# A decoder layer with a routed mixture of experts: the router's selection, one-hots, ranks and positions for two tiles at once every second step, and the scatters of a tile one step later

## The chip, the cores and the metric

The kernel runs on one core of one Trainium2 chip. The metric is device microseconds (us) of one execution, the lower the better. The engines are named as in the profile: PE is TensorE's matmul, PEld its weight load, DVE is VectorE, ACT is ScalarE, POOL is GpSimd, SP is SyncE, which here only issues DMAs.

## The reference

One decoder layer over 64 sequences of 64 tokens (4096 tokens, 256 wide): a self attention over the 16 heads of each token, a cross attention to a context with quantised projections, each with a residual and a layer norm, and a mixture of 16 experts. The part that the change touches is the router:

```python
scores = jax.nn.softmax(xt @ Wg.T, axis=-1)
sg = scores.reshape(T, G, E // G)              # 4 groups of 4 experts
gidx = jax.lax.top_k(sg.max(axis=-1), TOPK_G)[1]
gmask = jax.nn.one_hot(gidx, G).sum(axis=1) > 0
masked = jnp.where(gmask[:, :, None], sg, -jnp.inf).reshape(T, E)
topi = jax.lax.top_k(masked, TOPK)[1]          # 4 experts of each token
```

The output is the token's four expert results weighted by the scores, plus a shared expert and the residual, and a last layer norm.

## The kernel before, in words

The 4096 tokens are 32 tiles of 128. The first half of the program is a software pipeline written out in full: step i of `steps` handles tile i (self products), i-1 (self attention, keys and values), i-2 (cross query, scores, softmax), i-3 (cross mix, projection, layer norm), i-4 (router logits and selection, shared expert's gate) and i-5 (positions, shared expert's output, scatter). Every engine has its own `emit`, whose order of instructions is fixed; engines meet on semaphores.

On DVE, `emit` runs in each step: three of the four head sums (`self_scores`, L1149), then `woven` (which takes one instruction from each stage in turn) over `cross_query` (`q_sb`, L1210), `positions` (L1351 to L1365) and `router_max` (L1257); `shared_out` (`base`, L1342); the last head sum; `woven` over self softmax and mix (L1155 to L1180, its end is `attn`) and `cross_mix` (`c_inv` L1229 to `o_round` L1144); and last `woven` over `cross_softmax` (L1218, L1221), `router` (L1269 to L1323), the self residual, norm and quantisation (L1189 to L1144) with the shared gate (L1331, L1335), and `cross_resid` (L1245 to L1252).

`router` is a chain of 15 groups of DVE instructions of one tile: the softmax's division, the maximum of each group, the two best groups (`v.max`, `v.max_index`), a mask, the four best experts (again `v.max`, `v.max_index`), then one-hots (`onehot`, L1318) and their sum (`member`, L1323). In the next step PE's `ranks` (L581) multiplies `member` with a triangle and with ones, and `positions` turns the counts into the row of the sorted list that each token goes to. POOL's `scatter` (L980) then sends the tile's rows there with four indirect DMAs of 128 rows; ahead of it in POOL's order is `self_products` (L972), behind it are the inverse square roots of the two layer norms (L959, L961, L996), `x1_bp` (L1001) and three copies of the selection into the row (L1005 to L1007), which wait for `top_idx`.

PE's order in a step: transposed cross probabilities, keys and values, transposed inputs, the shared expert's output, the query product (`ps_b`, L571), `ranks`, the logits, the cross mix (L543), the query transposed, cross scores (L558), the shared expert's up product (L589), then the transposition of `attn` (L565 on `ps_a`), output product (L651), projection (L571 on `ps_c`), up product, and the next tile's query and key product (L472).

After step 36 the DVE turns the counts into a list of 144 tiles of sorted rows; SP fills the ends of the experts' lists (L425), waits for all scatters (`sent`, L428) and begins to load sorted tiles (L439). The second half of the program is the pass of those tiles through their experts, and a last layer norm.

Of the kernel before, what the change touches and what calls it, by code (L numbers as in the profile page):

```python
# [88 lines left out]
def decoder(nc, a, out):  # L89
    with ExitStack() as ctx:  # L90
# [112 lines left out]
        e_exp = sb("e_exp", [P, EXPERTS])  # L203
        e_sum = sb("e_sum", [P, 1])
        e_inv = sb("e_inv", [P, 1])
        score = sb("score", [P, EXPERTS])
        g_max = sb("g_max", [P, 8])
        g_top = sb("g_top", [P, 8])
        g_idx = sb("g_idx", [P, 8], U32)
        g_idx_f = sb("g_idx_f", [P, 2])  # L210
        g_one = sb("g_one", [P, GROUPS])
        g_pen = sb("g_pen", [P, GROUPS])
        e_in = sb("e_in", [P, EXPERTS])
        e_masked = sb("e_masked", [P, EXPERTS])
        top = sb("top", [P, 8])
        top_idx = sb("top_idx", [P, 8], U32)
# [6 lines left out]
        row_of = sb("row_of", [P, EXPERTS])  # L223
# [68 lines left out]
        g_sel = ps_own[:, 16:16 + GROUPS]  # L292
        pos_f = ps_own[:, 20:20 + TOPK]
        iota_own = ps_own[:, 24:24 + EXPERTS]
        onehot = ps_own[:, 40:168].rearrange("p (s k e) -> p s k e", s=2, k=TOPK)
        row_at = ps_own[:, 168:232].rearrange("p (k e) -> p k e", k=TOPK)
# [33 lines left out]
        def live(i, lag):  # L330

            return i is None or 0 <= i - lag < TILES

# [129 lines left out]
        def _(pe):  # L463
# [112 lines left out]
            def ranks(t):  # L576

                pe.wait_ge(S["member_ready"], t.n + 1)
# [3 lines left out]
                last.then_inc(S["rank_mm"], 1)  # L582
# [18 lines left out]
            def emit(t, i):  # L601
# [16 lines left out]
                if live(i, 5):  # L618
                    ranks(e)
# [23 lines left out]
                if live(i, 3):  # L643

                    free(pe, S["exp_route"], c.n)
                    free(pe, S["rank_read"], c.n - 1)
                    transposed(ps_c, o_round, S["oint_ready"], S["oint_t_mm"], c)
# [78 lines left out]
            pe.wait_ge(S["pos_ready"], TILES)  # L726
# [17 lines left out]
        def _(act):  # L744
# [53 lines left out]
            def emit(t, i):  # L798
# [24 lines left out]
                if live(i, 4):  # L823
                    act.wait_ge(S["negmax_ready"], d.n + 1)
                    activate(e_exp[:], ps_c[:, 0:EXPERTS], ACT.Exp, bias=neg_max[:], accum_out=e_sum[:])\
                        .then_inc(S["exp_route"], 1)
# [75 lines left out]
        def _(pool):  # L902
# [73 lines left out]
            def scatter(t):  # L976
                alone(pool, S["pos_ready"], t.n + 1, S["pool_waited"])
                alone(pool, S["routed"], t.n + 1, S["pool_waited"])
                for j in range(TOPK):
                    g.indirect_dma_start(out=sorted_dram, out_offset=bass.IndirectOffsetOnAxis(ap=pos[:, t.ring, j:j + 1], axis=0),  # L980
                                         in_=x2[:, t.ring], in_offset=None).then_inc(sent[t.ring], 16)

            def emit(t, i):
                a_, c, d, e = t.later(-1), t.later(-3), t.later(-4), t.later(-5)
                if live(i, 0):
                    self_products(t)
                if live(i, 5):
                    scatter(e)
# [13 lines left out]
                if live(i, 4):  # L1002

                    alone(pool, S["topidx_ready"], d.n + 1, S["pool_waited"])
                    g.tensor_copy(x2[:, d.ring, DIM:DIM + TOPK], top_idx[:, 0:TOPK])  # L1005
                    g.tensor_copy(x2[:, d.ring, DIM + TOPK:DIM + 2 * TOPK], top[:, 0:TOPK])
                    g.tensor_copy(x2[:, d.ring, DIM + 2 * TOPK:], token_row[:, bass.ds(d.n, 1), :].rearrange("p a k -> p (a k)"))\  # L1007
                        .then_inc(S["routed"], 1)
# [45 lines left out]
        def _(dve):  # L1054
# [207 lines left out]
            by_group = score[:].rearrange("p (g e) -> p g e", e=per)  # L1262

            def router(t):

                n = t.n + 1
                step, at = S["route_step"], t.n * 13
                dve.wait_ge(S["exp_route"], n)
# [3 lines left out]
                v.tensor_scalar(score[:], e_exp[:], e_inv[:], None, ALU.mult).then_inc(step, 1)  # L1272
                yield
                dve.wait_ge(step, at + 2)
                v.tensor_reduce(g_max[:, 0:GROUPS], by_group, axis=X, op=ALU.max).then_inc(step, 1)
# [8 lines left out]
                dve.wait_ge(step, at + 5)  # L1284
                v.tensor_copy(g_idx_f[:], g_idx[:, 0:2]).then_inc(step, 1)
                yield
                dve.wait_ge(step, at + 6)
                v.tensor_scalar(g_one[:], iota_e[:, 0:GROUPS], g_idx_f[:, 0:1], None, ALU.is_equal)\
                    .then_inc(step, 1)
                yield  # L1290
                dve.wait_ge(step, at + 7)
                v.scalar_tensor_tensor(g_sel, iota_e[:, 0:GROUPS], g_idx_f[:, 1:2], g_one[:], ALU.is_equal, ALU.add)\
                    .then_inc(step, 1)
                yield
                dve.wait_ge(step, at + 8)

                v.tensor_scalar(g_pen[:], g_sel, 1.0, None, ALU.subtract).then_inc(step, 1)
                yield
                v.tensor_tensor(e_in[:].rearrange("p (g e) -> p g e", e=per), by_group,
                                g_sel.unsqueeze(2).broadcast_to([P, GROUPS, per]), ALU.mult)\  # L1300
                    .then_inc(step, 1)
                yield
                dve.wait_ge(step, at + 10)
                free(dve, S["routed"], t.n)
                v.tensor_tensor(e_masked[:].rearrange("p (g e) -> p g e", e=per),
                                e_in[:].rearrange("p (g e) -> p g e", e=per),
                                g_pen[:].unsqueeze(2).broadcast_to([P, GROUPS, per]), ALU.add)\
                    .then_inc(step, 1)
                yield
                alone(dve, step, at + 11, S["dve_waited"])  # L1310
                v.max(top[:], e_masked[:]).then_inc(step, 1)
                yield
                alone(dve, step, at + 12, S["dve_waited"])
                v.max_index(top_idx[:], top[:], e_masked[:]).then_inc(S["topidx_ready"], 1)
                yield
                dve.wait_ge(S["topidx_ready"], n)
                wide = [P, TOPK, EXPERTS]
                v.tensor_tensor(onehot[:, t.slot], iota_own.unsqueeze(1).broadcast_to(wide),  # L1318
                                top_idx[:, 0:TOPK].unsqueeze(2).broadcast_to(wide), ALU.is_equal).then_inc(step, 1)
                yield  # L1320
                dve.wait_ge(step, at + 13)
                with nc.allow_low_precision(reason="sums of at most four zeros and ones"):
                    v.tensor_reduce(member[:, t.slot], onehot[:, t.slot].rearrange("p k e -> p e k"), axis=X, op=ALU.add)\  # L1323
                        .then_inc(S["member_ready"], 1)
                yield
# [18 lines left out]
            def positions(t, i):  # L1344
                n = t.n + 1
                if live(i, 4):
                    dve.wait_ge(S["logit_mm"], t.n + 2)
                step, at = S["pos_step"], t.n * 3
                dve.wait_ge(S["rank_mm"], n)
                free(dve, S["rank_read"], t.n)  # L1350
                v.tensor_tensor(row_of[:], ps_c[:, EXPERTS:2 * EXPERTS], next_row[:, t.slot], ALU.add).then_inc(step, 1)  # L1351
                v.tensor_tensor(next_row[:, 1 - t.slot], ps_c[:, 2 * EXPERTS:3 * EXPERTS], next_row[:, t.slot], ALU.add)\
                    .then_inc(S["rank_read"], 1)
                yield
                dve.wait_ge(step, at + 1)
                wide = [P, TOPK, EXPERTS]
                v.tensor_tensor(row_at, onehot[:, t.slot], row_of[:].unsqueeze(1).broadcast_to(wide), ALU.mult)\
                    .then_inc(step, 1)
                yield
                dve.wait_ge(step, at + 2)  # L1360
                v.tensor_reduce(pos_f, row_at, axis=X, op=ALU.add).then_inc(step, 1)
                yield
                dve.wait_ge(step, at + 3)
                free(dve, sent[t.ring], t.lap * (16 * TOPK))
                v.tensor_copy(pos[:, t.ring], pos_f).then_inc(S["pos_ready"], 1)  # L1365
                yield

            def emit(t, i):
# [22 lines left out]
                def those(*stages):  # L1391
                    woven(*(stage(tile) for stage, tile, lag in stages if live(i, lag)))
# [10 lines left out]
                those((cross_softmax, b, 2), (router, d, 4), (self_out_then_gate, a_, 1), (cross_out, c, 3))  # L1403
# [14 lines left out]
            dve.wait_ge(S["rank_read"], TILES)  # L1418
# [18 lines left out]
            dve.wait_ge(S["rank_mm"], TILES + 1)  # L1437
# [130 lines left out]
```

## Time and profile before

| what | value |
|---|---|
| median of 3 runs | 1084.5 us (1082.24 to 1087.4) |
| the profiled execution, its own time | 1084.26 us |
| its span, first to last instruction | 1082.4 us |
| busy in the span | PE 911.2, PEld 698.3, DVE 773.6, ACT 534.3, POOL 671.6 us |
| granted TensorE clock, mean | 0.945 of full speed |
| instructions of DVE, POOL | 2809, 794 |

Busy shares are means over stages with different limits, so the stages are to be read one by one. In a timeline a line gives start, duration and, in brackets, how long the engine had been idle before it and what ended that. Lines in order may overlap: the next instruction of an engine can start before the one ahead has ended.

### The profile page before, as it was taken

What the parts mean: (1) busy time and instruction counts of PE and PEld (TensorE: products, weight loads), DVE (VectorE), ACT (ScalarE), POOL (GpSimd) and SP (SyncE); (2) the same over time, 40 slices, a digit from 0 to 9 for tenths busy, and PEclk for the clock granted to TensorE, in tenths of its full rate; (3) what the DMA queues carried; (4) which work ended last, traced back from release to release, by engine and by line L of the source; (5) the groups of instructions that cost most, each with busy time, mean ns of one, the idle gap of its engine ahead of it and who ended that gap; (6) DMA issues with size and microseconds to landing.
All of it is one profiled execution on the core that took longest, in us unless ns stands there. A gap on an engine that the chain in (4) does not pass through costs nothing. (4 is left out here: it accounts for less than half of the span.)

```text
span 1082.4 us, 25279 instructions
## 1 busy us (share of the span) xinstructions
PE 911.2 (84%) x6554; PEld 698.3 (65%) x6585; DVE 773.6 (71%) x2809; ACT 534.3 (49%) x1313; POOL 671.6 (62%) x794
## 2 busy tenths in 40 slices
PE   3689939999999999999998645999999999999910
PEld 1367727777777777777777544777777777777700
DVE  5579749898999999898989742555565555655554
ACT  0357737777777777777777611222222222222214
POOL 4655727787877777787875431656656565656643
PEclk9899969999999999999999966999999999999965
DMA  3042742212212121212151123666666666566577
GB/s 113 25 167 77 213 115 71 71 59 62 66 56 79 47 76 51 71 56 66 61 215 67 46 96 96 105 107 104 106 104 104 105 103 108 103 105 105 93 213 272
DMA packets 84598, 107.16 MB, mean 99 GB/s; under 512 B 10215, under 2 KB 74314, under 8 KB 84171
## 3 DMA queue, kind: packets, MB, share of 16 engines
q1 hardware_dynamic: 56339, 65.60, 20.2%
q0 software_dynamic: 26880, 36.32, 18.8%
q10 hardware_dynamic: 1296, 4.19, 1.0%
q8 instruction: 43, 0.70, 0.3%
q14 instruction: 40, 0.33, 0.1%
HBM read 52.57 MB, written 53.51 MB: 98 GB/s over the span
## 5 line engine op out<-in xcount | busy, mean ns | idle before, releaser
L1024 POOL DMA_INDIRECT sum_rows<-prod,sum_row x144 | 223.4, 1551 | 168.5 <-DVE sum_row L1461 122.9
L972 POOL TENSOR_TENSOR prod<-qk 128x256 f32<-128x256 f32 (+3 forms) x128 | 192.8, 1538 | 15.5 <-ACT qk L748 15.5
L980 POOL DMA_INDIRECT sorted_rows<-x,pos x128 | 132.3, 1033 | 55.4 <-issue 34.9
L719 PE MATMUL ps_a<-w,c_prob_t 88*128 x576 | 148.3, 379 | 0.7 <-DVE c_prob_t L1453 0.7
L719 PEld LDWEIGHTS ps_a<-w,c_prob_t 88*128 88x128 f32 x576 | 108.6, 189 | 39.8 <-issue 5.2
L748 ACT ACTIVATE k_blk<-ps_kv 128x256 f32<-128x256 f32 x144 | 55.3, 384 | 138.7 <-PE ps_kv L680 138.6
L1149 DVE TENSOR_REDUCE ps_qkv<-prod 128x16 f32<-128x256 f32 (+3 forms) x128 | 98.7, 817 | 11.4 <-POOL prod L972 11.4
L710 PE MATMUL ps_qkv<-w,k_blk 128*128 x288 | 99.8, 469 | 0.0
L710 PE MATMUL ps_score<-w,k_blk 128*128 x288 | 97.7, 462 | 0.0
L774 ACT ACTIVATE k_blk<-ps_kv,k_bias_blk,k_scale_blk 128x128 f32<-128x128 f32 x256 | 95.4, 454 | 0.1
L1470 DVE TENSOR_SCALAR prod<-ps_a,hit_gate 128x256 f32<-128x256 f32 x144 | 69.7, 484 | 33.3 <-PE ps_a L719 31.9
L680 PE MATMUL ps_kv<-ident,k_blk 128*128 128x128 f32 x288 | 57.7, 282 | 18.8 <-DMA k_blk<-sorted_rows 16.7
L1447 DVE TENSOR_TENSOR k_blk<-k_blk,ps_qkv 128x176 f32<-128x176 f32 x72 | 24.4, 338 | 64.4 <-ACT k_blk L860 64.4
L589 PEld LDWEIGHTS ps_b<-x_t,ws 128*128 128x128 f32 x512 | 62.3, 199 | 12.0 <-issue 11.9
L589 PE MATMUL ps_b<-x_t,ws 128*128 128x128 f32 x512 | 68.5, 289 | 0.0
L472 PE MATMUL ps_qkv<-wqkv,xt_in 128*128 128x512 f32 x128 | 65.8, 639 | 2.6 <-DVE ps_qkv L1122 1.8
L680 PEld LDWEIGHTS ps_kv<-ident,k_blk 128*128 128x128 f32 x288 | 36.6, 143 | 43.2 <-issue 32.8
L1453 DVE COPY c_prob_t<-ps_c 88x256 f32<-88x256 f32 x144 | 59.6, 414 | 4.7 <-PE ps_c L688 4.0
L959 POOL TENSOR_TENSOR veps<-mv,eps 128x1 f32<-128x1 f32 x64 | 11.7, 184 | 81.1 <-DVE mv L1195 81.0
L860 ACT ACTIVATE k_blk<-ps_qkv 128x176 f32<-128x176 f32 x72 | 22.8, 317 | 78.9 <-PE ps_qkv L710 78.9
L1447 DVE TENSOR_TENSOR k_blk<-k_blk,ps_score 128x176 f32<-128x176 f32 x72 | 24.3, 338 | 51.4 <-ACT k_blk L860 51.3
L710 PEld LDWEIGHTS ps_qkv<-w,k_blk 128*128 128x128 f32 x288 | 49.6, 192 | 17.3 <-issue 0.5
(227 smaller groups left out, 2170.3 us busy)
## 6 DMA issues: line engine op xcount, KB each, us to landing
k_blk<-sorted_rows SPq DMA_DIRECT2D x144, 133.0 KB, 2.1
w<-in_w SPq DMA_DIRECT2D x3, 2816.0 KB
w<-sum_rows SPq DMA_DIRECT2D x14, 512.0 KB, 6.4
sum_rows<-zeros SPq DMA_DIRECT2D x8, 528.0 KB, 4.6
xt_in<-in_x_t SPq DMA_DIRECT2D x32, 128.0 KB, 2.5
ctx_in<-in_ctx_t SPq DMA_DIRECT2D x32, 128.0 KB
x_in<-in_x SPq DMA_DIRECT2D x32, 128.0 KB, 2.2
sum_rows<-base SPq DMA_DIRECT2D x32, 128.0 KB, 2.6
```

What stands on the lines that cost most here:

```text
L472: mm(ps_qk, xt_in[:, t.slot, k], wqkv[:, k, 0:2 * DIM], start=(k == 0), stop=False)
L589: last = mm(bank[0:width, (w * len(columns) + j) * P:(w * len(columns) + j + 1) * P], ws13[:, k, w * SHARED + at:w * SHARED + at + width], ...
L680: last = nc.tensor.transpose(ps_kv[:, k * P:(k + 1) * P], row_in[:, c % RING, k * P:(k + 1) * P], ident[:])
L710: last = mm(up[:, 0:SHARED], row_t[:, c % 2, k], w13[:, k, bass.ds(e * SHARED, SHARED)], start=(k == 0), stop=(k == KC - 1))
L719: last = mm(ps_a[:, 0:DIM], hidden_t[0:HALF, (c - 1) % 2, j], w2[:, j, bass.ds(e_before * DIM, DIM)], start=(j == 0), stop=(j == 1))
L774: last = activate(k_blk[:, t.slot, k, h], ps_kv[:, k * P:(k + 1) * P], ACT.Identity, bias=k_bias_blk[:, k, h:h + 1], scale=k_scale_blk[:, ...
L972: last = g.tensor_tensor(products(t, r), q[:, 4 * r:4 * r + 4].unsqueeze(2).broadcast_to(shape), k[:, 0:m].unsqueeze(1).broadcast_to(shape ...
L980: g.indirect_dma_start(out=sorted_dram, out_offset=bass.IndirectOffsetOnAxis(ap=pos[:, t.ring, j:j + 1], axis=0), in_=x2[:, t.ring], in_of ...
L1024: g.indirect_dma_start(out=sum_dram[c % SUMS], out_offset=bass.IndirectOffsetOnAxis(ap=sum_row[:, k:k + 1], axis=0), in_=down[:, k], in_of ...
L1149: last = v.tensor_reduce(raw[:, 4 * r:4 * r + 4, 0:4 * (r + 1)], products(t, r), axis=X, op=ALU.add)
L1453: v.tensor_copy(hidden_t[0:rows, c % 2, 0:chunks].rearrange("p j n -> p (j n)"), ps_c[0:rows, 0:chunks * P]).then_inc(S[pre + "_h_t_sb"], 1)
L1470: v.tensor_scalar(down[:, c % RING], ps_a[:, 0:DIM], hit_gate[:, c % 2:c % 2 + 1], None, ALU.mult)\
```

## The change

The selection buffers (`e_exp` to `top_idx`, `row_of`) get a second tile's slot. ACT still writes `e_exp` tile by tile. `router` runs only in steps in which tile i-4 is the second of a pair (i odd from 5 on), over both tiles: the elementwise instructions and sums are twice as wide, `v.max` and `v.max_index` stand twice; the group mask is one comparison over both winners and a sum in place of two scalar comparisons. The one-hots and `member` leave `router` for `members`, at the head of the next step's DVE program. `ranks` (five matmuls where two tiles had four) and `positions` run in that step, i even, for the pair. POOL's copies run once for a pair, after the router. `scatter` sends tile i-6 in step i, and in the last step, 36, tiles 30 and 31. Waits count pairs where they counted tiles.

```diff
             def ranks(t):
+                first, second, total = (ps_c[:, k * EXPERTS:(k + 1) * EXPERTS] for k in (1, 2, 3))
+                pe.wait_ge(S["member_ready"], t.n // 2 + 1)
                 free(pe, S["exp_route"], t.n + 1)
-                for k, left in enumerate((before, ones_b)):
-                    last = mm(ps_c[:, (k + 1) * EXPERTS:(k + 2) * EXPERTS], left[:], member[:, t.slot], start=True, stop=True)
+                mm(first, before[:], member[:, 0], start=True, stop=True)
+                mm(second, before[:], member[:, 1], start=True, stop=False)
+                mm(second, ones_b[:], member[:, 0], start=False, stop=True)
+                mm(total, ones_b[:], member[:, 0], start=True, stop=False)
+                mm(total, ones_b[:], member[:, 1], start=False, stop=True).then_inc(S["rank_mm"], 1)
...
-                if live(i, 5):
-                    scatter(e)
+                if live(i, 6):
+                    scatter(f)
+                if i == LAST - 1:
+                    scatter(t.later(-5))
...
-                if live(i, 4):
-                    alone(pool, S["topidx_ready"], d.n + 1, S["pool_waited"])
+                if second_of_pair(i, 4):
+                    two = slice(d.ring - 1, d.ring + 1)
+                    alone(pool, S["topidx_ready"], d.n // 2 + 1, S["pool_waited"])
...
                 alone(dve, step, at + 3, S["dve_waited"])
-                v.max(g_top[:], g_max[:]).then_inc(step, 1)
-                yield
-                alone(dve, step, at + 4, S["dve_waited"])
-                v.max_index(g_idx[:], g_top[:], g_max[:]).then_inc(step, 1)
+                v.max(g_top[:, 0], g_max[:, 0]).then_inc(step, 1)
+                v.max(g_top[:, 1], g_max[:, 1]).then_inc(step, 1)
+                yield
+                alone(dve, step, at + 5, S["dve_waited"])
+                v.max_index(g_idx[:, 0], g_top[:, 0], g_max[:, 0]).then_inc(step, 1)
+                v.max_index(g_idx[:, 1], g_top[:, 1], g_max[:, 1]).then_inc(step, 1)
...
-                v.tensor_scalar(g_one[:], iota_e[:, 0:GROUPS], g_idx_f[:, 0:1], None, ALU.is_equal)
-                v.scalar_tensor_tensor(g_sel, iota_e[:, 0:GROUPS], g_idx_f[:, 1:2], g_one[:], ALU.is_equal, ALU.add)
+                v.tensor_tensor(g_hit, iota_e[:, 0:GROUPS].unsqueeze(1).unsqueeze(1).broadcast_to(pairs),
+                                g_idx_f[:].unsqueeze(3).broadcast_to(pairs), ALU.is_equal).then_inc(step, 1)
+                v.tensor_reduce(g_sel, g_hit.rearrange("p s k g -> p s g k"), axis=X, op=ALU.add).then_inc(step, 1)
...
+                v.max(top[:, 0], e_masked[:, 0]).then_inc(step, 1)
+                v.max(top[:, 1], e_masked[:, 1]).then_inc(step, 1)
+                yield
+                alone(dve, step, at + 15, S["dve_waited"])
+                v.max_index(top_idx[:, 0], top[:, 0], e_masked[:, 0])
+                v.max_index(top_idx[:, 1], top[:, 1], e_masked[:, 1]).then_inc(S["topidx_ready"], 1)
+                yield
+            wide = [P, 2, TOPK, EXPERTS]
+            def members(t):
+                n, step, at = t.n // 2 + 1, S["pos_step"], t.n // 2 * 4
                 dve.wait_ge(S["topidx_ready"], n)
+                free(dve, S["rank_mm"], n - 1)
+                v.tensor_tensor(onehot, iota_own.unsqueeze(1).unsqueeze(1).broadcast_to(wide),
+                                top_idx[:, :, 0:TOPK].unsqueeze(3).broadcast_to(wide), ALU.is_equal).then_inc(step, 1)
+                dve.wait_ge(step, at + 1)
+                    v.tensor_reduce(member[:], onehot.rearrange("p s k e -> p s e k"), axis=X, op=ALU.add)
...
+                if second_of_pair(i, 5):
+                    members(e)
                 if live(i, 1):
                     dve.wait_ge(S["qk_prod"], a_.n + 1)
                     self_scores(a_, range(QUADS - 1))
-                those((cross_query, b, 2), (lambda t: positions(t, i), e, 5), (router_max, d, 4))
+                those((cross_query, b, 2), (lambda t: positions(t, i), e, 5 if second_of_pair(i, 5) else None), (router_max, d, 4))
...
-                those((cross_softmax, b, 2), (router, d, 4), (self_out_then_gate, a_, 1), (cross_out, c, 3))
+                those((cross_softmax, b, 2), (router, d, 4 if second_of_pair(i, 4) else None), (self_out_then_gate, a_, 1), (cross_out, c, 3))
```

## Rows read from the trace of the kernel before

**Rows 1.** Busy by stretch: length, engines' busy us (instructions), PEclk, DMA share, GB/s.
```profile
0.00:172.03 172.03, 119.18 (x965) 87.02 (x973) 116.02 (x348) 82.46 (x204) 95.43 (x141) 0.91 0.36 113
172.03:590.83 418.80, 387.03 (x3593) 309.48 (x3617) 380.98 (x1370) 310.15 (x744) 311.49 (x431) 1.00 0.23 75
...
657.67:1082.40 424.73, 368.69 (x1728) 271.20 (x1728) 241.66 (x937) 117.66 (x320) 241.55 (x180) 0.93 0.62 121
```

**Rows 2.** Who waited for whom, PE, 172.03 to 590.83: us, times, longest.
```profile
PE ps_a L565 <- DVE attn L1180: 24.0, 24, 1.1
```

**Rows 3.** Timeline of DVE in one cycle: start us, duration us, instruction.
```profile
317.22 0.41 DVE L1202 TENSOR_SCALAR x<-resid,mv,rstd 128x256 f32<-128x256 f32 x1 [0.57 <-POOL rstd L961]
...
319.83 0.16 DVE L1305 TENSOR_TENSOR e_masked<-e_in,g_pen 128x16 f32<-128x16 f32 x1
...
320.46 0.09 DVE L1314 MATCH_VALUE_LOAD top_idx<-top,e_masked 128x8 f32 x1
...
320.74 0.23 DVE L1318 TENSOR_TENSOR ps_qkv<-ps_qkv,top_idx 128x64 f32<-128x64 f32 x1
...
321.15 1.87 DVE L1149 TENSOR_REDUCE ps_qkv<-prod 128x16 f32<-128x256 f32 x3
322.93 0.47 DVE L1210 SCALAR_TENSOR_TENSOR q_sb<-ps_b,x_scale,row_bc 128x256 f32<-128x256 f32 x1
323.32 0.16 DVE L1351 TENSOR_TENSOR row_of<-ps_c,next_row 128x16 f32<-128x16 f32 x1
...
324.16 0.42 DVE L1342 TENSOR_TENSOR base<-ps_a,x 128x256 f32<-128x256 f32 x1
...
325.90 0.25 DVE L1229 RECIPROCAL c_inv<-ps_qkv 128x16 f32<-128x16 f32 x1
...
328.76 0.42 DVE L1180 TENSOR_TENSOR attn<-v_sum,prob_sum 128x256 f32<-128x256 f32 x1
```

**Rows 4.** Timeline of PE in the same cycle.
```profile
324.61 0.66 PE L543 MATMUL ps_qkv<-v_blk,c_prob_t 128*64 128x34 f32 x16
...
329.32 0.41 PE L565 MATMUL ps_a<-ident,attn 128*128 128x128 f32 x2 [1.00 <-DVE attn L1180]
```

**Rows 5.** Timeline of ACT in the same cycle.
```profile
325.38 1.14 ACT L748 ACTIVATE v_blk<-ps_kv 64x128 f32<-64x128 f32 x4 [0.20 <-PE ps_qkv L543]
327.20 0.42 ACT L822 ACTIVATE prob<-shifted 128x256 f32<-128x256 f32 x1 [0.69 <-DVE shifted L1162]
```

**Rows 6.** Groups of instructions, whole span: busy us, mean ns, idle before.
```profile
L1162 DVE TENSOR_TENSOR shifted<-ps_qkv,row_max 128x256 f32<-128x256 f32 x32 | 13.3, 414 | 0.1
...
L1318 DVE TENSOR_TENSOR ps_qkv<-ps_qkv,top_idx 128x64 f32<-128x64 f32 x32 | 7.4, 232 | 1.2 <-DVE top_idx L1314 0.2
...
L1311 DVE MAX8 top<-e_masked 128x8 f32<-128x16 f32 x32 | 5.7, 178 | 4.7
...
L581 PE MATMUL ps_c<-member,before 128*128 128x16 bf16 x32 | 5.5, 173 | 0.0
...
L1279 DVE MAX8 g_top<-g_max 128x8 f32<-128x8 f32 x32 | 4.9, 153 | 0.1
```

**Rows 7.** Busy by stretch, as in rows 1, of the long pause in step 7.
```profile
132.00:148.00 16.00, 3.90 (x50) 3.03 (x49) 0.00 (x0) 1.56 (x6) 6.83 (x6) 0.75 0.66 170
```

**Rows 8.** Timeline of PE in step 35, and busy by stretch there.
```profile
625.24 2.90 PE L598 MATMUL ps_a<-ws,sh_hidden 128*128 128x256 f32 x6 [0.85 <-DVE sh_hidden L1335]
```
```profile
625.00:630.00 5.00, 4.76 (x17) 4.07 (x18) 0.94 (x8) 1.91 (x5) 0.00 (x0) 0.50 0.00 0
630.00:635.00 5.00, 4.35 (x21) 4.00 (x20) 3.94 (x21) 1.77 (x3) 3.14 (x4) 0.50 0.25 81
```

**Rows 9.** Timelines of POOL and SP after the last step.
```profile
642.37 0.96 POOL L980 DMA_INDIRECT sorted_rows<-x,pos  x1 [0.30 <-issue]
```
```profile
639.43 17.19 SPq L425 DMA_DIRECT2D sorted_rows<-zeros  x16
```

**Rows 10.** Timeline of PE: the output product after the pause, and in the cycle above.
```profile
154.37 2.07 PE L651 MATMUL ps_a<-wout,attn_t 128*128 128x256 f32 x4
```
```profile
330.21 1.13 PE L651 MATMUL ps_a<-wout,attn_t 128*128 128x256 f32 x4 [0.26 <-ACT attn_t L748]
```

More of the change, by code:

```diff
@@ L202, in decoder @@
         neg_max = sb("neg_max", [P, 1])
[L203 to L216, printed above, removed]
+        e_exp = sb("e_exp", [P, 2, EXPERTS])
+        e_sum = sb("e_sum", [P, 2])
+        e_inv = sb("e_inv", [P, 2])
+        score = sb("score", [P, 2, EXPERTS])
+        g_max = sb("g_max", [P, 2, 8])
+        g_top = sb("g_top", [P, 2, 8])
+        g_idx = sb("g_idx", [P, 2, 8], U32)
+        g_idx_f = sb("g_idx_f", [P, 2, 2])
+        g_pen = sb("g_pen", [P, 2, GROUPS])
+        e_in = sb("e_in", [P, 2, EXPERTS])
+        e_masked = sb("e_masked", [P, 2, EXPERTS])
+        top = sb("top", [P, 2, 8])
+        top_idx = sb("top_idx", [P, 2, 8], U32)
         token_row = sb("token_row", [P, TILES, 2])
@@ L222, in decoder @@
         next_row = sb("next_row", [P, 2, EXPERTS])
[L223 removed]
+        row_of = sb("row_of", [P, 2, EXPERTS])
         pos = sb("pos", [P, RING, TOPK], U32)
@@ L1261, in _ @@
             per = EXPERTS // GROUPS
-            by_group = score[:].rearrange("p (g e) -> p g e", e=per)
+            by_group = score[:].rearrange("p s (g e) -> p s g e", e=per)
             def router(t):
-                n = t.n + 1
-                step, at = S["route_step"], t.n * 13
-                dve.wait_ge(S["exp_route"], n)
+                n, at = t.n // 2 + 1, t.n // 2 * 15
+                step = S["route_step"]
+                groups, experts = [P, 2, GROUPS, per], [P, 2, EXPERTS]
+                dve.wait_ge(S["exp_route"], t.n + 1)
                 v.reciprocal(e_inv[:], e_sum[:]).then_inc(step, 1)
@@ L1271, in router @@
                 dve.wait_ge(step, at + 1)
-                v.tensor_scalar(score[:], e_exp[:], e_inv[:], None, ALU.mult).then_inc(step, 1)
+                v.tensor_tensor(score[:], e_exp[:], e_inv[:].unsqueeze(2).broadcast_to(experts), ALU.mult).then_inc(step, 1)
                 yield
                 dve.wait_ge(step, at + 2)
-                v.tensor_reduce(g_max[:, 0:GROUPS], by_group, axis=X, op=ALU.max).then_inc(step, 1)
+                v.tensor_reduce(g_max[:, :, 0:GROUPS], by_group, axis=X, op=ALU.max).then_inc(step, 1)
@@ L1297, in router @@
+                yield
+                dve.wait_ge(step, at + 9)
+                v.tensor_reduce(g_sel, g_hit.rearrange("p s k g -> p s g k"), axis=X, op=ALU.add).then_inc(step, 1)
+                yield
+                dve.wait_ge(step, at + 10)
                 v.tensor_scalar(g_pen[:], g_sel, 1.0, None, ALU.subtract).then_inc(step, 1)
                 yield
-                v.tensor_tensor(e_in[:].rearrange("p (g e) -> p g e", e=per), by_group,
-                                g_sel.unsqueeze(2).broadcast_to([P, GROUPS, per]), ALU.mult)\
-                    .then_inc(step, 1)
+                v.tensor_tensor(e_in[:].rearrange("p s (g e) -> p s g e", e=per), by_group,
+                                g_sel.unsqueeze(3).broadcast_to(groups), ALU.mult).then_inc(step, 1)
@@ L1302, in router @@
                 yield
[L1303 to L1308, printed above, removed]
+                dve.wait_ge(step, at + 12)
+                free(dve, S["routed"], n - 1)
@@ L1309, in router @@
+                v.tensor_tensor(e_masked[:].rearrange("p s (g e) -> p s g e", e=per),
+                                e_in[:].rearrange("p s (g e) -> p s g e", e=per),
+                                g_pen[:].unsqueeze(3).broadcast_to(groups), ALU.add).then_inc(step, 1)
                 yield
-                alone(dve, step, at + 11, S["dve_waited"])
-                v.max(top[:], e_masked[:]).then_inc(step, 1)
+                alone(dve, step, at + 13, S["dve_waited"])
+                v.max(top[:, 0], e_masked[:, 0]).then_inc(step, 1)
@@ L1344, in positions @@
             def positions(t, i):
-                n = t.n + 1
+                k, two = t.n // 2, slice(t.ring - 1, t.ring + 1)
+                step, at = S["pos_step"], k * 4
                 if live(i, 4):
                     dve.wait_ge(S["logit_mm"], t.n + 2)
[L1348 to L1352, printed above, removed]
+                dve.wait_ge(S["rank_mm"], k + 1)
+                free(dve, S["rank_read"], k)
+                v.tensor_tensor(row_of[:], ps_c[:, EXPERTS:3 * EXPERTS].rearrange("p (s e) -> p s e", s=2),
+                                next_row[:, k % 2].unsqueeze(1).broadcast_to([P, 2, EXPERTS]), ALU.add).then_inc(step, 1)
+                v.tensor_tensor(next_row[:, 1 - k % 2], ps_c[:, 3 * EXPERTS:4 * EXPERTS], next_row[:, k % 2], ALU.add)\
                     .then_inc(S["rank_read"], 1)
                 yield
[L1355 to L1359, printed above, removed]
                 dve.wait_ge(step, at + 2)
-                v.tensor_reduce(pos_f, row_at, axis=X, op=ALU.add).then_inc(step, 1)
+                v.tensor_tensor(onehot, onehot, row_of[:].unsqueeze(2).broadcast_to(wide), ALU.mult).then_inc(step, 1)
                 yield
                 dve.wait_ge(step, at + 3)
-                free(dve, sent[t.ring], t.lap * (16 * TOPK))
-                v.tensor_copy(pos[:, t.ring], pos_f).then_inc(S["pos_ready"], 1)
+                v.tensor_reduce(pos_f, onehot, axis=X, op=ALU.add).then_inc(step, 1)
+                yield
+                dve.wait_ge(step, at + 4)
+                for ring in (t.ring - 1, t.ring):
+                    free(dve, sent[ring], t.lap * (16 * TOPK))
+                v.tensor_copy(pos[:, two], pos_f).then_inc(S["pos_ready"], 1)
                 yield
@@ L1391, in those @@
                 def those(*stages):
-                    woven(*(stage(tile) for stage, tile, lag in stages if live(i, lag)))
+                    woven(*(stage(tile) for stage, tile, lag in stages if lag is not None and live(i, lag)))
+                if second_of_pair(i, 5):
+                    members(e)
                 if live(i, 1):
```

58 lines of the change are left out of this document (21 added, 37 removed).

## The prediction

> **What bounds the kernel now.** I read the busy time by stretch first [rows 1]. The program falls into a start with one long pause (to 172.0 us), 24 equal cycles (172.03 to 590.83, 418.8 / 24 = 17.45 us each), the end of the pipeline, and the expert pass (424.7 us), which contains no instruction that the change touches. In the 24 cycles PE is busy 387 of 418.8 us and DVE 381: neither can be called the bound from shares alone, so I read next who waited for whom. PE's main wait is for DVE's `attn`: 24.0 us in 24 waits, 1.0 per cycle [rows 2]. That 1.0 us per cycle is all that a faster DVE can give back before PE is without a pause there. The timelines of one cycle then show how the two are tied together. DVE waits 0.57 us for POOL's `rstd` and otherwise runs its program almost without a gap; `attn` begins at 328.76 and ends at 329.18 [rows 3], and PE's transposition starts at 329.32 [rows 4]. So the engines meet once per step, and a step that DVE makes shorter cannot lend its gain to the next one beyond that meeting point.
>
> I count a cycle from one transposition of `attn` to the next. After the change there are two kinds. From an even step to the following odd one ("light"), DVE has neither router, one-hots nor positions. From an odd step to an even one ("heavy"), it has all of them, for two tiles.
>
> **The light cycle.** Removed from DVE's order are, among others, everything from `e_masked` to the head sums, 321.15 - 319.83 = 1.32 us, and the positions between `row_of` and `base`, 324.16 - 323.32 = 0.84 less 0.08 for `router_max`, which stays: 0.76 [rows 3]. The router's earlier instructions stand between dependent instructions of the other stages, so their removal leaves mostly gaps; I count nothing for them. That is 2.1 us off DVE's work, but not off the cycle. `c_inv`, now at 325.90, needs PE's cross mix, which ends at 324.61 + 0.66 = 325.27 [rows 3, 4]. PE comes to that point without a wait on DVE, so it comes no sooner. DVE then waits there, `c_inv` starts near 325.30 instead of 325.90, and what follows it up to `attn` is unchanged: **0.60 us saved**. ACT gives nearly the same limit: its copy of the values ends at 325.38 + 1.14 = 326.52, and `prob` behind it, now at 327.20, can gain 0.68 at most [rows 5]. So the upper end is 0.68; for the lower I take 0.40, if the semaphore and the in-order weave around `c_inv` cost the 0.20 that ACT shows after the same matmuls [rows 5].
>
> **The heavy cycle.** Nothing leaves it, and it gets the second tile's share:
> - A second `v.max` over groups, ahead of the self norm's statistics. One lasts 0.153 [rows 6], but an independent instruction starts before its forerunner ends: `row_of` at 323.32 while `q_sb` runs to 323.40 [rows 3], 0.08 early. So 0.07, at most 0.15. The second `v.max_index` over groups falls in the 0.57 us wait for `rstd`: nothing. If that cover were gone it would cost the 0.28 below.
> - Wider elementwise work. 64 elements take 232 ns, 256 take 414 [rows 6]: 0.95 ns for each element more. `e_in` and `e_masked` with 16 more: 0.03. `onehot` and `member` with 64 more, 0.06 each: 0.12. `row_of`, the product, the sum and the cast in positions: 0.14. The lower end for all three is nothing, if width is free; the upper adds 0.12.
> - A second `v.max` over experts: 0.178 less 0.08 is 0.10, at most 0.18 [rows 6]. A second pair of match load and `v.max_index`: 320.74 - 320.46 = 0.28 with its wait [rows 3], I take 0.25, and 0.17 as the lower end, the index search alone.
> - The mask's two instructions are swapped for two of other forms, hidden between the dependent steps of the self quantisation: nothing; 0.1 if not.
>
> The sum is 0.07 + 0.03 + 0.12 + 0.14 + 0.10 + 0.25 = **0.71 us lost**, between 0.34 and 1.02. The Trainium skill, "VectorE: DVE Perf Modes", section "The DRAIN you can't avoid", has a next instruction wait until the pipeline has emptied, but lets one that is not held start earlier. By the first half of that rule both second `v.max` would cost their full length, and the sum would be 0.16 higher per pair; the trace shows the second half for neighbours that don't depend on each other, by the 0.08 above.
>
> **Per pair** this is 0.71 - 0.60 = +0.11 us, and 12 pairs give **+1.3** (0.34 - 0.68 to 1.02 - 0.40: -4.1 to +7.4).
>
> **What is hidden.** `ranks` has five matmuls for a pair; each lasts 0.17 [rows 6], so at most 0.5 more in a heavy cycle, where PE waits over 1.0 for `attn` [rows 2]. `q_sb` comes later there by all that stands ahead of it, and PE with it: the same wait covers it. The new waits of `members` (`topidx_ready`, and `rank_mm` of the pair before) are met by DVE's own forerunner and by a matmul two steps old; queued behind them is the whole of DVE's step, so they count as dependences only. On POOL the copies' wait for `top_idx` is gone in every second step and `self_products` starts earlier, but none of the rows of a cycle has DVE waiting for it. Each scatter moves behind one more `self_products`, and POOL's inverse square roots still come after it; with positions known a step sooner for the second tile, its four DMAs wait less. Their place in the last step is another matter: eight instead of four must follow the last positions. The last DMA starts at 642.37, and four more at 1.27 us (0.96 and a 0.30 gap) end near 648.4. SP issues its 16 fills until 639.43 + 17.19 = 656.62 [rows 9] before it needs them: 8 us of cover, and without it 5.1 us lost.
>
> **The rest of the pipeline.** The first heavy cycle after the pause: +0.7 (0.3 to 1.0). The pause itself, 132 to 148 us, has DVE at 0.00 busy while 170 GB/s move [rows 7]; `base` waits for a store behind the expert weights. One tile's scatters (4 x 128 rows of 1064 bytes, 0.54 MB) leave that time: at most 0.54 / 0.170 = 3.2 us, nothing if the store's own queue decides. I take -1.0, nearer to nothing since it is one queue's order that holds the store. At the end, step 34 has no router, so PE's 0.85 us wait for the shared gate [rows 8] goes: -0.9. PE runs there at a granted clock of 0.50 (1.2 GHz) for 9.1 busy us; were the clock kept at 2.4 GHz by the shorter gap, 4.5 us would go, and +0.5 is the other end, the wider members and positions.
>
> **Sum.** The profiled execution took 1084.26 us, 1.86 beyond its span and 0.24 under the median of 1084.5. 1084.26 + 1.3 + 0.7 - 1.0 - 0.9 = **1084.4 us**. About 0.5%, 5.4 us, is what a measurement of this kernel can tell from no change; so I forecast none. The terms alone reach from 1079 to 1092, since the ends of all hardly meet.
>
> **Rivals.**
> 1. *Slower: the second instructions don't overlap.* Place: the heavy cycle's chain of `v.max` and `v.max_index` and the four double-wide instructions. Price 1.02 a pair, with the light cycle giving only 0.40: 0.62 x 12 + 1.0 - 1.9 = +6.5, 1091 us. It decides from a net of 0.45 us a pair (5.4 / 12). For it: these instructions carry waits, and a dependent one starts after its forerunner. Against it: the overlap in rows 3. Chance 0.18.
> 2. *Slower: PE's clock falls in the heavy cycle,* whose wait for `attn` grows from 1.0 to 1.7 us. After the 17 us pause the output product took 2.07 us, in a cycle 1.13 [rows 10]; 0.94 x 12 = 11, 1096 us. Against it: with 1.0 us waits the clock stays at 1.00 for 24 cycles [rows 1]. Chance 0.07.
> 3. *Faster at the edges.* The pause and the end give their full 3.2 and 4.5, pairs cancel: 1084.3 + 0.7 - 7.7 = 1077 us. For it: the clock of 0.50 follows a gap that gets shorter. Chance 0.15.
> 4. *Faster: DVE's instruction count decides.* If light cycles could lend their slack to heavy ones, DVE would be relieved until PE's whole wait is gone: 1084.4 - 24 = 1060 us. Against it: one `attn` per step ties both engines, and PE's own order holds `c_inv`. Chance 0.08. The Trainium skill, same page, "Rules for kernel authors", advises for chained instructions to cut their number and not their semaphores; by that advice this rival would be the expected case.
>
> **How the numbers follow.** The forecast's case has 0.52, all of it counted as no change. Faster by over 0.5%: rivals 3 and 4, 0.23. Slower: rivals 1 and 2, 0.25. The range leaves out rival 4 and rival 2 (0.15 together): from 1077 (rival 3) to 1093 (rival 1 with its own spread).
>
> **What would show it.** Right: cycles alternate, near 16.85 and 18.15 us; in the light one DVE waits for PE at `q_sb` or `c_inv` and PE's wait for `attn` is about 0.4; in the heavy one that wait is about 1.7; DVE's busy time falls by over 1 us per step and the time stays. The loads of sorted rows start where SP's fills end. Wrong: equal cycles, a light cycle under 16.4, a heavy one over 18.5, PE's clock under 1.00 between 172 and 590 us, or SP waiting for `sent`.

## The result and the profile after

The changed kernel took 1092.76 us (median of 20 runs, 1088.82 to 1099.82) beside 1087.38 us (20 runs) of the kernel before in the same comparison: a ratio of 1.0051 [1.0034, 1.0068]. In a second set of runs the same two kernels stood at 1089.28 and 1087.92 us, 1.0014 [0.9992, 1.0036]. So it is slower by up to 0.7%, clear of no change in the first set and not in the second. The profiled execution took 1092.69 us, its span is 1090.8 us: 8.4 more than the span before. (The medians lie 5.4 apart; the profiled execution before was 3.1 under its median.)

The busy time by stretch of the 24 cycles and of three single ones, as in [rows 1]:

```profile
174.31:600.96 426.65, 394.91 (x3628) 314.81 (x3628) 364.25 (x1177) 311.26 (x744) 302.52 (x394) 0.98 0.22 73
...
317.23:335.77 18.54, 17.65 (x149) 14.24 (x149) 13.97 (x36) 13.30 (x33) 14.22 (x17) 0.91 0.24 75
335.77:353.88 18.11, 16.28 (x154) 12.96 (x154) 16.57 (x64) 12.74 (x32) 11.27 (x17) 1.00 0.14 45
353.88:370.53 16.65, 15.84 (x149) 12.77 (x149) 13.71 (x36) 12.93 (x32) 13.38 (x17) 1.00 0.23 73
```

DVE has 364.25 us of work where it had 380.98, and 193 instructions fewer; the stretch is 426.65 us long where it was 418.80. A heavy cycle (64 DVE instructions) lasts 18.11 and a light one (36) 16.65: the alternation that was forecast. But the second row is a light cycle too (the same 36 instructions) and lasts 18.54, at a mean granted clock of 0.91. Of the twelve light cycles seven take 16.64 to 16.66, and five take 18.30 to 18.54, each at 0.91. Those five cost 8.8 us more than five of the others; without them the stretch would be 0.9 us shorter than before.

PE's timeline over a heavy cycle's end and the start of the long light one, and ahead of it the same instructions after a light cycle:

```profile
295.30 0.66 PE L546 MATMUL ps_qkv<-v_blk,c_prob_t 128*64 128x34 f32 x16
...
299.41 0.41 PE L568 MATMUL ps_a<-ident,attn 128*128 128x128 f32 x2 [0.40 <-DVE attn L1188]
...
301.37 1.03 PE L574 MATMUL ps_c<-wp_t,oint_t 128*128 128x256 f32 x4
...
317.79 0.41 PE L568 MATMUL ps_a<-ident,attn 128*128 128x128 f32 x2 [1.41 <-DVE attn L1188]
...
318.67 1.16 PE L657 MATMUL ps_a<-wout,attn_t 128*128 128x256 f32 x4 [0.26 <-ACT attn_t L754]
319.64 0.41 PE L658 MATMUL ps_a<-bias,ones_b 128*128 128x256 bf16 x1
319.83 1.91 PE L574 MATMUL ps_c<-wp_t,oint_t 128*128 128x256 f32 x4
...
354.44 0.41 PE L568 MATMUL ps_a<-ident,attn 128*128 128x128 f32 x2 [1.42 <-DVE attn L1188]
```

The reader is to see three things. PE waits 0.40 us for `attn` after a light cycle and 1.41 after a heavy one (0.4 and 1.7 were forecast). After the wait of 1.41 the projection (L574) takes 1.91 us instead of 1.03: PE runs at 1.2 instead of 2.4 GHz there. And the last row has a wait of the same length, after which the clock stayed at 1.00 (it opens the cycle of 16.65 above): the wait makes a fall possible, it does not decide it.

Why a fall costs its whole length in a light cycle is read from DVE, first in a light cycle at full clock, then in the long one:

```profile
293.62 0.48 DVE L1218 SCALAR_TENSOR_TENSOR q_sb<-ps_b,x_scale,row_bc 128x256 f32<-128x256 f32 x1 [1.27 <-PE ps_b L574]
296.01 0.26 DVE L1237 RECIPROCAL c_inv<-ps_qkv 128x16 f32<-128x16 f32 x1
...
298.84 0.42 DVE L1188 TENSOR_TENSOR attn<-v_sum,prob_sum 128x256 f32<-128x256 f32 x1
...
321.79 0.48 DVE L1253 SCALAR_TENSOR_TENSOR resid<-ps_c,o_scale,x_bp 128x256 f32<-128x256 f32 x1 [1.21 <-PE ps_c L574]
...
330.31 0.48 DVE L1218 SCALAR_TENSOR_TENSOR q_sb<-ps_b,x_scale,row_bc 128x256 f32<-128x256 f32 x1 [1.94 <-PE ps_b L574]
```

DVE waits for PE, so what PE loses moves `attn`. Before, its one wait for PE in a cycle was 0.3 us at `resid`:

```profile
DVE resid L1245 <- PE ps_c L571: 7.5, 24, 0.3
```

In a light cycle it is now 1.27 at `q_sb` alone, and 1.21 and 1.94 where PE is slow.

The rest of the 8.4 us: step 8 begins 2.6 us later (`attn` at 174.31 instead of 171.70; [rows 1] counts from the instruction behind it, at 172.03), the stretch takes 7.85 more, from there to SP's loads 67.6 us pass instead of 67.2, and the expert pass, which the change doesn't touch, is 2.5 us shorter. The first of these is no work of the change: a second execution of the changed kernel reached step 8 at 172.00 instead of 174.31, with the same instructions, and a clock of 1.00 instead of 0.82 between 60 and 80 us.

### The profile page after: what moved, and what is told of

It is laid out like the page before. It is cut to its first block, busy times and chain, and to the rows that moved or that the text cites. A ratio compares the mean times of both kernels' runs of the same rounds, so it can differ in the third digit from the quotient of the medians.

```text
span 1090.8 us, 24910 instructions
## 1 busy us (share of the span) xinstructions
PE 916.9 (84%) x6600; PEld 703.5 (64%) x6601; DVE 748.8 (69%) x2553; ACT 535.7 (49%) x1313; POOL 660.7 (61%) x746
## 4 chain that ended last, share of the span: by engine, by line
PE 58%; DVE 22%; DMA 6%; issue 6%; ACT 3%; POOL 3%; SPq 2%; DVEq 0%; ACTq 0%; POOLq 0%
PE ps_a L725 11%; PE ps_qkv L716 8%; PE ps_score L716 8%; PE ps_a L657 4%; PE ps_c L574 3%; DVE ps_qkv L1157 3%; PE ps_kv L686 3%; PE ps_qkv L475 3%; PE ps_c L694 3%; PE ps_a L604 2%; DMA sum_rows<-base 2%; DMA out_rows<-k_blk 2%; PE ps_qkv L546 2%; PE ps_kv L497 1%; PE ps_a L568 1%
## 5 line engine op out<-in xcount | busy, mean ns | idle before, releaser
L978 POOL TENSOR_TENSOR prod<-qk 128x256 f32<-128x256 f32 (+3 forms) x128 | 192.8, 1538 | 16.6 <-ACT qk L754 16.1
L986 POOL DMA_INDIRECT sorted_rows<-x,pos x128 | 127.3, 995 | 48.4 <-issue 36.2
L595 PEld LDWEIGHTS ps_b<-x_t,ws 128*128 128x128 f32 x512 | 59.6, 191 | 12.0 <-issue 11.9
L595 PE MATMUL ps_b<-x_t,ws 128*128 128x128 f32 x512 | 65.6, 281 | 0.0
L866 ACT ACTIVATE k_blk<-ps_score 128x176 f32<-128x176 f32 x72 | 22.9, 317 | 75.8 <-PE ps_score L716 75.8
```

The costliest lines, as they stand in the source:

```text
L595: last = mm(bank[0:width, (w * len(columns) + j) * P:(w * len(columns) + j + 1) * P], ws13[:, k, w * SHARED + at:w * SHARED + at + width], ...
L978: last = g.tensor_tensor(products(t, r), q[:, 4 * r:4 * r + 4].unsqueeze(2).broadcast_to(shape), k[:, 0:m].unsqueeze(1).broadcast_to(shape ...
```

## The experiments

Theory: the pairing itself gains a little, and the longer wait after a heavy cycle lets PE's clock fall in the light cycle, which is PE's. Rivals: the wider and doubled instructions cost more than counted; POOL's moved scatters disturb; executions simply differ. The first four kernels share one set of runs of the kernel before (1087.92 us), the others another (1086.02 us).

**The changed kernel again.**

> The changed kernel once more, to have it beside the others. In its first profile the undisturbed cycles measure 18.12 (heavy) and 16.65 us (light), a pair 34.77 against 34.91 before; 5 of 12 light cycles take 18.3 to 18.5 us with a granted clock of 0.91. Clock theory: again 3 to 6 long light cycles, each with half clock right after a heavy cycle's wait for attn, 1090 to 1096 us. Schedule theory (the second instructions cost): the number of long light cycles varies freely and the time stays near 1092.

Ratio 1.0014 [0.9992, 1.0036]; span 1091.2 us, the 24 cycles 426.17. Again five light cycles of 18.30 to 18.35 and seven of 16.65, though not all at the same steps. One heavy cycle shows 0.91 too and takes 18.37; there the clock fell behind a wait of PE of 0.43 us for `q_sb`, in the middle of the cycle. The stretch repeats, the total less well, since other stretches vary by some microseconds too.

**PE kept busy in the heavy cycle's wait.**

```diff
                     free(pe, S["sh_down_sb"], a_.n - 3)
+                    if second_of_pair(i, 5):
+                        for _ in range(10):
+                            nc.tensor.transpose(ps_a[:, 2 * P:3 * P], ident[:], ident[:])
                     transposed(ps_a, attn, S["attn_ready"], S["attn_t_mm"], a_)
```

> The changed kernel with ten 128x128 transpositions of the identity into an unused part of ps_a, which nobody reads, ahead of attn's transposition in each even step: PE works through the heavy cycle's wait of 1.4 us and computes nothing more of use. Clock theory: all light cycles at 16.65, the granted clock 1.00 through the 24 cycles, about 5 x 1.7 = 8 us less than the changed kernel, 1084 or so. Schedule theory: no gain; heavy cycles stay at 18.1 or get longer by what the ten exceed the wait, within 2 us of the changed kernel.

1086.69 us, ratio 0.9991 [0.9972, 1.0009]. The 24 cycles, and a light and a heavy one:

```profile
175.89:593.02 417.13, 399.14 (x3739) 319.69 (x3738) 362.87 (x1177) 310.16 (x744) 301.73 (x394) 1.00 0.22 75
315.04:331.63 16.59, 16.08 (x151) 12.77 (x149) 13.65 (x37) 12.90 (x32) 13.30 (x17) 1.00 0.24 74
331.63:349.76 18.13, 17.32 (x166) 14.01 (x164) 16.59 (x64) 12.98 (x32) 12.19 (x18) 1.00 0.16 54
```

All twelve light cycles take 16.58 to 16.60 at a clock of 1.00: useless work on PE shortens the stretch by 9.0 us. That settles the clock as the cause there. It also isolates the pairing: 417.13 against 418.80 before, 1.7 us gained. The medians of this set moved less, from 1089.28 to 1086.69, 2.6 us where about 8 were expected. The profiled execution without the fill, 1093.0, is the second longest of its twelve, so a usual one may lose less to the clock; the cycles of the others are not on record. (The profiled execution with the fill came to step 8 at 175.89 and so shows less of the 9.0 us in its span of 1085.0.)

**The same in the kernel before,** seven such transpositions in each step from 5 on.

> The kernel before with seven such transpositions in each step from 5 on, in its wait of 1.0 us. Clock theory: its clock stays at 1.00 in the 24 cycles anyway, so the same time within 3 us; cycles 17.45. If the kernel before loses its slower runs (up to 1097) this way, its own clock is part of the comparison.

Ratio 0.9985 [0.9966, 1.0004]; the 24 cycles take 419.38 us at a clock of 1.00, where they had 418.80. The fill gives nothing where the clock doesn't fall, so it is not a gain of its own.

**The kernel before with a longer wait.** In every even step DVE first sums 672 zeros into a scratch column.

```diff
+                if live(i, 5) and i % 2 == 0:
+                    v.tensor_reduce(waste[:], zeros[:, 0:672], axis=X, op=ALU.max)
```

> The kernel before with one sum over 672 columns on DVE (about 0.7 us, read by nobody) at the head of each even step from 6 on: every second wait of PE for attn grows from 1.0 to 1.7, with no part of the change. Clock theory: besides 0.7 us in 13 cycles (9 us), some of the following cycles run at half clock after attn and take 1 us or more longer, so 12 to 18 us over the kernel before. Schedule theory: 9 us over it and no cycle but the delayed ones longer than 17.45.

Ratio 1.0134 [1.011, 1.0159], the 24 cycles 429.14 us. Two of its cycles:

```profile
334.16:352.39 18.23, 16.93 (x146) 13.10 (x147) 16.64 (x60) 12.96 (x32) 13.87 (x19) 0.91 0.21 68
352.39:369.91 17.52, 16.77 (x159) 13.49 (x157) 15.88 (x58) 12.96 (x32) 12.23 (x18) 1.00 0.18 55
```

The clock falls here too (0.91 in four of the 24), but the cycle with the fall is no longer than its neighbours at 1.00 (18.21; one of the four takes 18.57), and the one behind it has 0.07 more than the usual 17.45 (0.06 to 0.17 in the four). PE's timeline in the first of the two:

```profile
347.18 0.59 PE L480 MATMUL ps_b<-wv_sum,xt_in 128*128 128x16 f32 x4 [0.48 <-DVE q_sb L1212]
...
348.73 1.98 PE L559 MATMUL ps_score<-k_blk,q_t 64*64 64x256 f32 x16
...
353.05 0.38 PE L566 MATMUL ps_a<-ident,attn 128*128 128x128 f32 x2
```

PE's longer wait did not come as planned: the delay gives it a new wait of 0.48 us for `q_sb` and one of 1.26 for `attn`, not one of 1.7. And the fall lies behind the first (the cross scores take 1.98 us instead of 1.09), as in the other three, behind 0.47, 0.47 and 0.81. The wait for `attn` is then gone from the last row: PE's slow work fills time in which it would have waited for DVE. A fall of the clock is thus not enough: its price depends on which engine bounds the cycle in which it lands. The total, 14.0 us over before, lies in the 12 to 18 that the clock theory gave, but not for its reason: the stretch is 10.3 longer, and twelve delays of 0.76 make 9.1 of that.

**A third instruction of each kind.** On top of the fill, each router gets one more `v.max` and one more `v.max_index` over experts, to tiles that nobody reads.

```diff
                 v.max(top[:, 0], e_masked[:, 0]).then_inc(step, 1)
+                v.max(top_x[:], e_masked[:, 1])
...
                 v.max_index(top_idx[:, 0], top[:, 0], e_masked[:, 0])
+                v.max_index(idx_x[:], top[:, 0], e_masked[:, 0])
```

> The changed kernel with the ten idle transpositions, and in each router a third v.max over experts and a third match load with v.max_index, to tiles that nobody reads. This prices the second instructions by one more of the same: by the prediction's terms (0.10 for v.max, 0.25 for the pair) the heavy cycle goes from 18.11 to 18.46 and the light one stays at 16.59; if they don't overlap (0.18 and 0.31 or more) to 18.60 or over; if an independent one starts ahead of its forerunner's end throughout (0.09 and 0.17) to 18.37. 24 cycles 420 to 424 us.

One execution, 1094.64 us. Where the clock holds, heavy cycles take 18.31 to 18.36 (one 18.67), cycle for cycle 0.22 more than with the fill alone (18.09 to 18.15). DVE's timeline:

```profile
341.56 0.18 DVE L1325 MAX8 top<-e_masked 128x8 f32<-128x16 f32 x1
341.66 0.16 DVE L1326 MAX8 top_x<-e_masked 128x8 f32<-128x16 f32 x1
341.73 0.16 DVE L1327 MAX8 top<-e_masked 128x8 f32<-128x16 f32 x1
...
342.11 0.17 DVE L1330 FIND_INDEX8 top_idx<-top,e_masked 128x8 uint32<-128x16 f32 x1
342.20 0.07 DVE L1331 MATCH_VALUE_LOAD idx_x<-top,e_masked 128x8 f32 x1
342.26 0.17 DVE L1331 FIND_INDEX8 idx_x<-top,e_masked 128x8 uint32<-128x16 f32 x1
342.34 0.07 DVE L1332 MATCH_VALUE_LOAD top_idx<-top,e_masked 128x8 f32 x1
```

Starts are 0.07 to 0.10 apart for `v.max` (which itself takes 0.16 to 0.18) and 0.14 from the second load to the third. Independent neighbours overlap throughout, so the rival that they would not is refuted; the lowest of the three expected values (18.37) was the right one. The clock fell in spite of the fill: two heavy cycles show 0.91 (and the last of the 24, as in the kernel before), and the light ones behind the two took 17.63 and 17.69. Those two falls lie behind waits of 0.64 and 0.57 us for `q_sb`, which the fill doesn't cover.

**The scatters of a pair together.** On top of the fill, both tiles are sent in the even step in which their positions are made.

```diff
-                if live(i, 6):
-                    scatter(f)
-                if i == LAST - 1:
-                    scatter(t.later(-5))
+                if second_of_pair(i, 5):
+                    scatter(f)
+                    scatter(t.later(-5))
```

> The changed kernel with the ten idle transpositions in even steps (full clock in the 24 cycles, 417.1 us) and its scatters undone the other way: both tiles of a pair in the even step in which their positions are made, eight DMAs there and none in the odd step. POOL then has 4 x 1.27 = 5.1 us more ahead of its inverse square roots in even steps, and 5.1 less in odd ones. If POOL's slack (busy 300 of 417 us) covers that, the cycles stay at 18.1 and 16.6 and the time within 0.3%; if not, DVE's wait for rstd grows from 0.7 us in one of the two cycles and the pair by 1 to 4 us, 12 to 48 us in all.

1127.2 us, ratio 1.0379 [1.0326, 1.0432]. POOL in an even step, eight sends in a row ahead of `rstd`:

```profile
324.67 1.07 POOL L989 DMA_INDIRECT sorted_rows<-x,pos  x1 [0.17 <-issue]
326.04 0.97 POOL L989 DMA_INDIRECT sorted_rows<-x,pos  x1 [0.30 <-issue]
...
333.64 0.96 POOL L989 DMA_INDIRECT sorted_rows<-x,pos  x1 [0.30 <-issue]
...
334.90 0.57 POOL L970 TENSOR_TENSOR rstd<-veps,neg_half 128x1 f32<-128x1 f32 x1
```

Light cycles grow from 16.59 to 19.10 (three to 20.5 to 20.8, at a clock of 0.92), heavy ones stay at 18.1. The waits of that kernel have DVE wait 54.8 us for `rstd` in 24 waits, up to 4.4 us. So the scatter one step later is what makes the pairing bearable: it keeps four sends in each step, and POOL's slack doesn't cover eight.

**The pair's one-hots, ranks and positions in the other cycle.** `members`, `ranks` and `positions` run one step later, in odd steps (the last pair in step 36), the scatters one step later still (30 and 31 after 29 in the last); the router stays. The waits that count steps follow.

```diff
+        def due(i):
+            if i == LAST - 1:
+                return Tile(0, TILES - 1)
+            return Tile(0, i - 6) if second_of_pair(i, 6) else None
...
-                if second_of_pair(i, 5):
-                    ranks(e)
+                if due(i):
+                    ranks(due(i))
...
-                if second_of_pair(i, 5):
-                    members(e)
+                pair = due(i)
+                if pair:
+                    members(pair)
...
-                those((cross_query, b, 2), (lambda t: positions(t, i), e, 5 if second_of_pair(i, 5) else None), (router_max, d, 4))
+                those((cross_query, b, 2), (lambda t: positions(pair, i), e, 5 if pair else None), (router_max, d, 4))
```

> The changed kernel with the one-hots, members, ranks and positions of a pair one step later (odd steps, the last pair in step 36), and the scatters of a tile one step later still. The router stays in the odd steps. So DVE's 0.55 us of one-hots and members and about 0.92 us of positions leave the cycle from an odd to an even step (18.13 us at full clock) and enter the other, where DVE waits for PE (16.6 us). Theory (both engines meet at attn in each step, so the larger of DVE's and PE's work in each single cycle counts): odd to even 16.6 to 16.9, even to odd 16.7 to 17.5, a pair 33.4 to 34.3 in place of 34.8, PE's waits for attn under 1.1 us in both cycles and so no fall of the granted clock; 24 cycles 401 to 412 us, the whole 1064 to 1078. Rival (the sum of DVE's work over a pair counts, or the second instructions themselves are what costs): the pair stays at 34.7 to 34.9, 24 cycles 417 to 419, the whole about 1085.

**1072.76 us, ratio 0.9889 [0.9848, 0.993]**: faster than the kernel before, by 1.1%. (The changed kernel did not run in this set; in its own two sets it was never below the kernel before.) The 24 cycles, one of each kind, and PE's wait:

```profile
169.52:581.71 412.19, 384.36 (x3610) 307.97 (x3631) 363.72 (x1178) 310.39 (x744) 304.01 (x396) 1.00 0.23 76
...
324.65:341.33 16.68, 15.81 (x148) 12.76 (x149) 15.19 (x58) 12.93 (x32) 10.12 (x16) 1.00 0.16 50
341.33:358.95 17.62, 16.32 (x155) 12.96 (x154) 15.11 (x44) 12.95 (x32) 15.46 (x18) 1.00 0.23 77
```
```profile
PE ps_a L574 <- DVE attn L1195: 18.9, 24, 1.2
```

DVE's work is the same as in the changed kernel (363.7 us against 364.3), but split 15.2 and 15.1 instead of 16.6 and 13.7. The pair takes 34.30 us, 0.6 under before; no wait for `attn` is longer than 1.2 us, and the clock stays at 1.00. The total came in as expected; the cycle from even to odd (17.62), the waits (to 1.2) and the stretch lie just above the ends given. Of the 12.8 us between the two profiled spans 6.6 lie in the 24 cycles, 2.2 ahead of them, 0.6 behind them, and 3.4 in the expert pass, which no edit touches; so about half of the 1.1% is shown to come from the cycles.

**The fill on top of that.**

> The kernel with the members one step later, and seven idle 128x128 transpositions of the identity (0.4 us at full clock) ahead of attn's transposition in every step from 5 on. If that kernel's clock already stays at 1.00 in the 24 cycles, the fill brings nothing there (within 0.2 us per cycle) and the times agree within 0.3%. If its clock still falls after some cycles, the fill takes those away: 1.7 us for each cycle that was PE-bound.

1073.17 us, 0.9912 [0.9876, 0.9948], the 24 cycles 413.35 us: nothing gained, since no cycle of that kernel had lost its clock. Seven transpositions last 0.93 us, not 0.4, which is more than PE's wait ahead of the cycle from even to odd; these take 17.78 instead of 17.62.

## Why the prediction missed, point by point

It forecast no change, 1084.4 us; measured was a small loss in the first comparison and none that can be told in the second. That 1092.76 still lies within 1077 to 1093 is luck: the range left rival 2 out, and its upper end was set by rival 1, which is refuted. What failed is **rival 2, given 0.07, and where it was placed**.

- *What failed.* The sum has no term for PE's clock: it counts 1.00 in all 24 cycles. "With 1.0 us waits the clock stays at 1.00 for 24 cycles" was taken as evidence against a fall with longer waits. It is evidence for waits of 1.0 us for `attn` alone, and the mean of 1.00 hid a fall in the last of the 24 cycles (573.03 to 590.50, at 0.90), behind a wait of 0.53 for `q_sb`. At 1.41 to 1.75 us the clock fell in five of twelve pairs, and that cost 8.8 us. The mechanism was rightly named, but the fall lands in the light cycle, after the wait, and not in the heavy one; and each costs 1.65 to 1.9 us there, twice the 0.94 read from the output product [rows 10], because more than that product runs slowly. Five falls of that size nearly match twelve at 0.94, 8.8 us against 11, by chance. The text's own test, PE's clock under 1.00 between 172 and 590 us, is what came in.
- *The light cycle* was to save 0.60 us, 0.68 at most; it saved 0.80 where the clock held. The reason given holds: `c_inv` starts 0.05 us after PE's cross mix ends. The upper end was too tight because it held PE's own path fixed: from `attn`'s transposition to the mix's end 13.21 us pass instead of 13.40 (282.75 to 295.96, and before 329.32 - 17.45 = 311.87 to 325.27, [rows 4]). The two rank products missing from the light cycle are part of that; the rest was not taken apart.
- *The heavy cycle* was to lose 0.71; ten of twelve take 18.10 to 18.15, 0.67 more than 17.45, and two take 18.39 and 18.46 at full clock. Inside the sum the second `v.max` and search were too dear (0.35; a third of each costs 0.22), and so, if the second costs what the third does, the other terms were too cheap. That their errors cancel is luck.
- *The pair* without falls: 18.12 + 16.65 = 34.77 instead of 34.90 at full clock, a gain of 0.13 where a loss of 0.11 was forecast; over the stretch -1.7 us (shown with the fill) instead of +1.3.
- *The edges.* The long pause was to give 1.0 us and gave nothing: `base` waits 16.8 us for the store where it waited 16.1, the lower end that was named; that the store's own queue decides, the reason given for it, fits but is not shown. The first heavy cycle behind the pause, costed at +0.7, lost 0.9 (19.91 us beside 19.02). At the end, from step 32's `attn` to SP's loads, 0.4 us are lost instead of 0.9 gained. PE waits for the shared gate still, 2.16 us in the last such row; and the cover held: POOL's eight last sends run to 659.2 while SP's fills run until 667.5.
- *Rival 1* (no overlap) is refuted by the third pair. *Rival 4* (the count of DVE's instructions decides) failed as argued: 16.7 us of DVE work vanished and the meeting at `attn` kept the stretch from shrinking. Moving part of the rest to the other cycle, with the count unchanged, took another 4.9 us off the 24 cycles (417.13 with the fill, 412.19).
- *The scatters* were costed at nothing, and as arranged they cost nothing. The slack behind that is thinner than the text suggests: eight sends in one step cost 3.8%.

## What to carry to other kernels

Where two engines meet once in every step, work that is batched into every second step counts twice: the heavy step sets its own length, and the light one falls to the other engine, so look at each kind of cycle alone and put the parts of the batch into different steps. A longer wait of TensorE is to be priced by what its clock may do after it, in the cycle that follows and by the engine that bounds that cycle; a clock that held at one wait says nothing of a longer one, nor of a new one elsewhere in the cycle. Whether it matters is quickly seen by filling the wait with idle matmuls.

## What the runs showed of the hardware that was not expected

PE's clock went to 1.2 GHz after single waits of 1.4 us in an engine that was busy some 90% of each cycle, and not after each of them: 1.41 to 1.44 us stand ahead of cycles with and without a fall. Nor does it take a long wait: the clock also fell behind 0.47 to 0.81 us for `q_sb` in the kernel before with the delay, and behind 0.43 once in the changed kernel, while in the kernel before it held behind 24 waits of 1.0 us for `attn`. So the length of the wait alone does not decide; what does stays open. The Trainium skill, "TensorE: Matmul & The Clock Gate", section "A second HAM failure mode: psum-queue depth-cycling", tells of a kernel in which short idle times between groups of matmuls let the clock swing between its two levels. These traces agree, with five falls behind the twelve longer waits for `attn` in each of two executions, and none behind them once they were filled, or kept to 1.2 us in the kernel with the members one step later.
